# Masked attention over 8192 rows: the low-part products of the weighted sums through Strassen's scheme, features on the partitions

### Which function is being tuned?

```python
Qn = cos_normalize(x @ Wq.T)            # x: 8192 x 256, Wq and Wk: 128 x 256
Kn = cos_normalize(x @ Wk.T)
att = softmax(where(adj > 0, Kn @ Qn.T, NEG), axis=1)   # adj: 8192 x 8192, int32
prop = att @ x                          # kept where the row of adj has an entry, else x
out = layernorm(x + 0.5 * prop + 0.5 * x)
```

### What does the change do?

In blocks 1 to 15 the features move to the partitions: tiles of 128 features are the weights, and the exponentials of 512 rows stream. The high features by `ph` and by `pl` are plain products (`direct`, eight of 512 columns in a step). The low features by `ph` go through Strassen's scheme in Winograd's form on 2 x 2 pieces: `strassen` has seven products of 256 columns where the plain scheme has eight. The sums of features that it needs (`t_sums`) are made once in block 0; the sums of exponentials (`s_sums`, four fp16 additions of 512 elements on each partition for two steps) are made on VectorE all through. At the end of a block the seven products are added up (`add_uv`, `add_up`), the result is transposed back on TensorE (`to_rows`, eight transposes into a buffer of scores, so that the scores of step 9 come behind the weighted sums of that step), and copied (`copy_z`). The row work stands in steps 9 to 15 of the next block; the scaling of x and the last step of the norm move from VectorE to ScalarE. Block 0 has the features on the partitions too, with plain products. The last block's tail has the same additions and transposes, in one piece.

```diff
-        xc = sb("xc", [P, N // P, 2 * D], FP16)
+
+
+        xh = sb("xh", [P, N // P, D], FP16)
+        xf = sb("xf", [P, STEPS, 7, P], FP16)
...
+        sums = xt[:].rearrange("p a h c -> p (a h c)").bitcast(FP16)\
+                    .rearrange("p (e w k c) -> p e w k c", e=2, w=2, k=4)
+
+        z = acc_s[:, 2:4, :].rearrange("p a (t d) -> p (a t) d", d=D)
...
-                        act.wait_ge(acc_ready, (TB - 1) * (i - 1) + t + 1)
+                for a in range(TB):
+                    if a < TB - 1:
+                        act.wait_ge(acc_ready, (TB - 1) * (i - 1) + a + 1)
                     else:
                         act.wait_ge(av_done, STEPS * (i + 1))
-                    nc.scalar.copy(acc_s[:, t, :], acc[:, t, :]).then_inc(acc_copied, 1)
+                    nc.scalar.copy(acc_s[:, a, :], acc[:, a, :]).then_inc(acc_copied, 1)
+
+            def copy_z(i):
+                act.wait_ge(z_ready, i + 1)
+                if isinstance(i, int) and i == 0:
+
+                    for u in range(2):
+                        act.wait_ge(k_stored[u], 16 * (BLOCKS // 2 - 1))
+                nc.scalar.copy(z.rearrange("p t d -> p (t d)"), sc[:, 0].rearrange("p a n -> p (a n)")).then_inc(z_copied, 1)
...
+            def scale_x(i):
+                act.wait_ge(x_factor, i + 1)
+                act.wait_ge(x_loaded, LOAD * (i + 1))
+                act.wait_ge(y_free, LOAD * (i + 1))
+                if isinstance(i, int) and i == 0:
+
+                    act.wait_ge(x_lo, STEPS)
+                for t in range(TB):
+                    nc.scalar.mul(y[:, t, :], x_row[:, t, :], x_fac[:, t:t + 1]).then_inc(x_scaled, 1)
+
+            def norm_rows(i):
+                act.wait_ge(rstd_ready, i + 1)
+                for t in range(TB):
+                    nc.scalar.activation(y[:, t, :], y[:, t, :], ACT.Identity, bias=shift[:, t:t + 1],
+                                         scale=rstd[:, t:t + 1]).then_inc(y_done, 1)
...
                         pack(n0 + CHUNK_STEPS * c, c % 2, s % CHUNK_STEPS)
-                    if isinstance(m0, int) and m0 == 0 and s == LAG - 1:
+                    if e == LAG - 1:
                         if isinstance(i, int) and i == 1:
...
                         else:
                             copy_acc(i - 1)
+                    if e == E_ROWS + 1:
+                        scale_x(i - 1)
+                    if e == E_ROWS + 7:
+                        norm_rows(i - 1)
             turns(act, turn, last_apart=True)
             high(TOTAL - 1, (TOTAL - 1) % EB)
+            act.wait_ge(last_m, 1)
+            nc.scalar.copy(acc_s[:, 2:4, :], acc[:, 2:4, :]).then_inc(last_copied, 1)
+            act.wait_ge(last_d, 2)
+            nc.scalar.copy(acc_s[:, 1, :], acc[:, 1, :]).then_inc(last_copied, 1)
             act.wait_ge(x_loaded, LOAD * BLOCKS)
...
+            def t_sums(g):
+
+
+                dve.wait_ge(av_done, TURN * (g + 1))
+                b11, b12, b21, b22, t2, t3, t4 = [xf[:, TURN * g:TURN * (g + 1), k, :] for k in range(7)]
+                nc.vector.tensor_tensor(t3, b22, b12, ALU.subtract).then_inc(t_made, 1)
+                dve.wait_ge(t_made, 4 * g + 1)
+                nc.vector.tensor_tensor(b12, b12, b11, ALU.subtract).then_inc(t_made, 1)
+                dve.wait_ge(t_made, 4 * g + 2)
+                nc.vector.tensor_tensor(t2, b22, b12, ALU.subtract).then_inc(t_made, 1)
+                dve.wait_ge(t_made, 4 * g + 3)
+                nc.vector.tensor_tensor(t4, b21, t2, ALU.subtract).then_inc(t_made, 1)
+
+            def s_sums(n, s):
+
+                base = 2 * (n - 2) - 2 * STEPS
+                if isinstance(n, int) and n == STEPS + 2:
+
+                    dve.wait_ge(projected, STEPS)
+
+                dve.wait_ge(av_done, n - 4)
+                dve.wait_ge(hi_done, n)
+                slot = (s - 2) % EB
+                two = ph[:, slot:slot + 2, :].rearrange("p w (u r c) -> p w u r c", u=STEP, r=2)
+                a11, a12, a21, a22 = two[:, :, 0, 0, :], two[:, :, 1, 0, :], two[:, :, 0, 1, :], two[:, :, 1, 1, :]
+                s1, s2, s3, s4 = [sums[:, slot // 2, :, k, :] for k in range(4)]
+                nc.vector.tensor_tensor(s1, a21, a22, ALU.add).then_inc(s_made, 1)
+                nc.vector.tensor_tensor(s3, a11, a21, ALU.subtract).then_inc(s_made, 1)
+                dve.wait_ge(s_made, base + 2)
+                nc.vector.tensor_tensor(s2, s1, a11, ALU.subtract).then_inc(s_made, 1)
+                dve.wait_ge(s_made, base + 3)
+                nc.vector.tensor_tensor(s4, a12, s2, ALU.subtract).then_inc(s_made, 1)
+
+
+            m1, m6, m7, m5 = acc_s[:, 2, 0:D], acc_s[:, 2, D:2 * D], acc_s[:, 3, 0:D], acc_s[:, 3, D:2 * D]
+            upper = slice(0, P - 1)
+
+            def add_uv(i):
                 dve.wait_ge(acc_copied, TB * (i + 1))
-                sums = acc_s[:, :, DF]
-                nc.vector.tensor_scalar(half_m[:], sums, 0.0, 0.5, ALU.is_gt, ALU.mult).then_inc(fin, 1)
-                nc.vector.tensor_scalar(r_max[:], sums, 1e-30, None, ALU.max).then_inc(fin, 1)
+                nc.vector.tensor_tensor(m6, m1, m6, ALU.add).then_inc(c_added, 1)
+                dve.wait_ge(c_added, ADDS * (i - 1) + 1)
+                nc.vector.tensor_tensor(m7, m6, m7, ALU.add).then_inc(c_added, 1)
+                dve.wait_ge(c_added, ADDS * (i - 1) + 2)
+                low = acc_s[:, 0, :].rearrange("p (r c) -> p r c", r=2)
+                nc.vector.tensor_tensor(low, low, acc_s[:, 2:4, 0:D], ALU.add).then_inc(c_added, 1)
+
+            def add_up(i):
+                high_half = acc_s[upper, 1, :].rearrange("p (r c) -> p r c", r=2)
+                nc.vector.tensor_tensor(high_half, high_half, m5[upper].unsqueeze(1).to_broadcast([P - 1, 2, D]), ALU.add)\
+                  .then_inc(c_added, 1)
+                dve.wait_ge(c_added, ADDS * (i - 1) + 4)
+                u_v = acc_s[upper, 2:4, :].rearrange("p a c -> p (a c)")[:, D:3 * D]
+                nc.vector.tensor_tensor(acc_s[upper, 1, :], acc_s[upper, 1, :], u_v, ALU.add).then_inc(c_added, 1)
...
+            def row_prop(i, tiles):
+                dve.wait_ge(fin, chained(i, 5))
+                for t in tiles:
+
+                    dve.wait_ge(x_scaled, TB * i + t + 1)
+                    nc.vector.scalar_tensor_tensor(y[:, t, 0:DF], z[:, t, 0:DF], r_half[:, t:t + 1], y[:, t, 0:DF],
                                                    ALU.mult, ALU.add).then_inc(fin, 1)

...
+                    e = m0 + s if isinstance(m0, int) else STEPS
+                    one = isinstance(i, int) and i == 1
+                    if s % 2 == 0 and not (one and e == 0):
+                        s_sums(n, s)
+                    if e == LAG:
+                        if one:
+                            t_sums(STEPS // TURN - 1)
+                        else:
+                            add_uv(i - 1)
+                    if e == LAG + 1 and not one:
+                        add_up(i - 1)
+                    if e == E_ROWS + 1:
+                        row_factors(i - 1)
+                    if e in (E_ROWS + 2, E_ROWS + 3):
+                        row_prop(i - 1, range(2 * (e - E_ROWS - 2), 2 * (e - E_ROWS - 1)))
+                    if e in (E_ROWS + 4, E_ROWS + 5):
+                        row_stats(i - 1, range(2 * (e - E_ROWS - 4), 2 * (e - E_ROWS - 3)))
+                    if e == E_ROWS + 5:
+                        row_moments(i - 1)
             turns(dve, turn, last_apart=True)
             low(TOTAL - 1, (TOTAL - 1) % EB)

-
+            s_sums(TOTAL, 0)
+
+
+            dve.wait_ge(last_copied, 1)
+            nc.vector.tensor_tensor(m6, m1, m6, ALU.add).then_inc(last_add, 1)
+            dve.wait_ge(last_add, 1)
+            nc.vector.tensor_tensor(m7, m6, m7, ALU.add).then_inc(last_add, 1)
+            dve.wait_ge(last_add, 2)
+            nc.vector.tensor_tensor(m6, m6, m5, ALU.add).then_inc(last_add, 1)
+            nc.vector.tensor_tensor(m5, m7, m5, ALU.add).then_inc(last_add, 1)
+            dve.wait_ge(last_add, 4)
+            dve.wait_ge(last_d, 1)
+            nc.vector.tensor_tensor(acc_s[:, 0, :].rearrange("p (r c) -> p r c", r=2),
+                                    acc[:, 0, :].rearrange("p (r c) -> p r c", r=2),
+                                    acc_s[:, 2:4, 0:D], ALU.add).then_inc(last_c, 1)
+            dve.wait_ge(last_copied, 2)
+            above = acc_s[upper, 1, :].rearrange("p (r c) -> p r c", r=2)
+            nc.vector.tensor_tensor(above, above, acc_s[upper, 2:4, D:2 * D], ALU.add).then_inc(last_c, 1)
...
+            def strassen(m, s, first, last_step):
+
+                slot = s % EB
+                def low(k):
+                    return xf[:, bass.ds(m, 1), k, :].rearrange("p a c -> p (a c)")
+                a11, a21, a12, a22 = [ph[:, slot, D * k:D * (k + 1)] for k in range(4)]
+                s1, s2, s3, s4 = [sums[:, slot // 2, slot % 2, k, :] for k in range(4)]
```

(188 more changed lines are left out.)

91 lines of the change are left out of this document (32 added, 59 removed).

### What did one profiled run look like?

How to read it: one execution, slowest core, us unless ns; L and a number is a source line. 1 busy time by engine, 2 the same in 40 slices (tenths; PEclk the granted TensorE clock), 3 DMA queues, 4 the chain that set the end, 5 groups by cost and what they waited for, 6 DMA issues and landing times.

```text
span 2095.2 us, 38809 instructions
## 1 busy us (share of the span) xinstructions
PE 2072.3 (99%) x12160; PEld 1212.9 (58%) x12160; DVE 1568.2 (75%) x1915; ACT 1577.9 (75%) x1727; POOL 135.4 (6%) x123
## 2 busy tenths in 40 slices
PE   7999999999999999999999999999999999999998
PEld 5777555555555555555555555555555555555676
DVE  6888877768686776867768686776868677686776
ACT  6777777777777777777777777777777777777775
POOL 4455000000000000000000000000000000000000
PEclk9999999999999999999999999999999999999999
DMA  9777866767667676766767666676766767676673
GB/s 191 196 187 186 167 140 131 166 136 156 134 142 156 131 163 138 156 131 140 160 126 165 140 150 136 140 162 130 158 140 133 156 136 163 131 156 140 137 151 65
DMA packets 557398, 310.16 MB, mean 148 GB/s; under 512 B 20272, under 2 KB 545584, under 8 KB 557360
## 3 DMA queue, kind: packets, MB, share of 16 engines
q1 hardware_dynamic: 556624, 309.15, 68.7%
q10 hardware_dynamic: 736, 0.52, 0.1%
HBM read 297.53 MB, written 12.06 MB: 148 GB/s over the span
## 4 chain that ended last, share of the span: by engine, by line
PE 97%; DMA 1%; DVE 1%; issue 0%; ACT 0%; SPq 0%; POOL 0%; POOLq 0%; DVEq 0%; ACTq 0%
PE acc L732 37%; PE acc L733 19%; PE sc L701 10%; PE sc L700 10%; PE sc L699 10%; PE acc L674 3%; PE acc L744 1%; PE acc L743 1%; PE acc L745 1%; PE acc L718 1%; PE acc L722 1%; PE acc L720 1%; PE acc L686 1%; DMA k_split<-acc_s 0%; DMA raw<-adj 0%
## 5 line engine op out<-in xcount | busy, mean ns | idle before, releaser
L732 PE MATMUL acc<-xc,ph 128*128 (+1 forms) x3584 | 1189.0, 379 | 1.9 <-ACT acc_s L366 1.9
L471 DVE SCALAR_TENSOR_TENSOR ex<-mask,ex 128x1024 f32<-128x1024 int8 x512 | 646.2, 1262 | 480.7 <-ACT ex L357 478.8
L733 PE MATMUL acc<-xc,pl 128*128 (+1 forms) x3584 | 976.9, 273 | 0.0
L357 ACT ACTIVATE ex<-sc 128x1024 f32<-128x1024 f32 x512 | 524.7, 1025 | 461.1 <-PE sc L701 460.1
L477 DVE TENSOR_TENSOR pl<-ex,ph 128x1024 f16<-128x1024 f32 x512 | 624.8, 1220 | 0.0
L732 PEld LDWEIGHTS acc<-xc,ph 128*128 128x128 f16 x3584 | 350.6, 98 | 425.5 <-issue 2.3
L346 ACT ACTIVATE packed<-raw 128x1024 int8<-128x1024 int32 x512 | 542.5, 1060 | 1.7 <-DMA raw<-adj 1.7
L352 ACT CAST ph<-ex 128x1024 f16<-128x1024 f32 x512 | 531.7, 1038 | 0.4 <-DVE ex L471 0.4
L733 PEld LDWEIGHTS acc<-xc,pl 128*128 128x128 f16 x3584 | 350.7, 98 | 87.8
L699 PE MATMUL sc<-kk,qh 128*128 (+1 forms) x1024 | 388.1, 379 | 0.0
L700 PE MATMUL sc<-kk,qh 128*128 (+1 forms) x1024 | 388.1, 379 | 0.0
(11 more groups left out here) (75 smaller groups left out, 789.2 us busy)
## 6 DMA issues: line engine op xcount, KB each, us to landing
raw<-adj SPq DMA_DIRECT2D x1024, 256.0 KB, 4.6
x_row<-x SPq DMA_DIRECT2D x96, 128.0 KB, 3.7
xt<-x_t SPq DMA_DIRECT2D x15, 512.0 KB, 5.9
out<-y SPq DMA_DIRECT2D x60, 128.0 KB, 3.9
y<-x SPq DMA_DIRECT2D x32, 128.0 KB, 2.7
k_split<-acc_s SPq DMA_DIRECT2D x14, 256.0 KB, 5.3
kk<-k_split SPq DMA_DIRECT2D x14, 256.0 KB, 4.2
xt<-x_t SPq DMA_DIRECT2D x2, 256.0 KB, 4.1
```

The costliest lines, as they stand in the source:

```text
L357: nc.scalar.activation(ex[:, s % EB, :], sc[:, (s + 1) % 2].rearrange("p a n -> p (a n)"), ACT.Exp, scale=1.0 / SCALE ** 2).then_inc(exp_d ...
L471: nc.vector.scalar_tensor_tensor(both, mask[:, slot, :, STEP * pair:STEP * (pair + 1)].rearrange("p n a -> p a n"), 0.0, both, ALU.is_gt, ...
L732: nc.tensor.matmul(acc[:, t, :], ph[:, slot, cols], x_both, start=(first and u == 0), stop=False)
L733: last = nc.tensor.matmul(acc[:, t, 0:D], pl[:, slot, cols], x_hi_u, start=False, stop=(stop and u == STEP - 1))
```

### What were the times without the change?

| | us |
|---|---|
| median of 3 executions | 2097.57 (2097.18 to 2097.84) |
| profiled execution, its own time | 2096.97 |
| its span | 2095.2 |
| TensorE matmuls, busy | 2072.3 (99%) |
| VectorE, busy | 1568.2 (75%) |
| ScalarE, busy | 1577.9 (75%) |
| chain of waits, share of TensorE | 97% |
| granted TensorE clock, mean | 0.999 |

### Did it help?

New time over old: 1.0732, so slower.

| | before | after |
|---|---|---|
| median, us | 2097.38 | 2250.70 (2249.52 to 2251.88, 4 executions) |
| span of the profiled execution | 2095.2 | 2250.1 |
| TensorE busy | 2072.3 (99%) | 2099.4 (93%) |
| VectorE busy | 1568.2 (75%) | 1918.0 (85%) |
| ScalarE busy | 1577.9 (75%) | 1643.5 (73%) |

The kernel became slower by 153 us: the ratio is 1.0732, with a 95% interval of 1.0714 to 1.0751.

A forecast was written before the change was run, and what follows sets the result against it. The prediction took TensorE to bound the kernel, at 3.90 us a step. It summed 2097.6 - 56 (matmuls) + 17 (transposes) + 5 (tail) + 65 (stalls behind VectorE) = 2128 us, with a range of 2065 to 2175.

The forecast's parts named there:

- the sum 2097.6 - 56 + 17 + 5 + 65 = 2128 us: Whole kernel: time before, less matmul savings, plus transposes, longer tail and VectorE's stalls of TensorE; chance of slower 0.58.
- TensorE saves 0.12 us in each of 480 steps, 56 us.: TensorE's matmuls in each step: eight products of 512 columns and seven of 256 take 2.48 us instead of 2.60.
- Eight transposes cost 1.2 us a block, and the tail 5 us.: TensorE's transposes in each block, 17 us in all; the 5 us for the longer tail was a guess.
- Two fp16 elements go through VectorE at once, about 1.5 us for the four additions.: VectorE's sums over two steps: 7.1 us in all, waits included, fitting on average; held likelier than 2.4 us.
- The rival: VectorE at L477's rate: 8.0 us where TensorE needs 7.55, about 2270 us with row work; held less likely, no separate chance.
- VectorE is full in steps 3 to 14: Each block: some 7 us of row work and additions fall there; VectorE's lag stalls TensorE directly.
- These stalls: TensorE's stalls behind VectorE's lag in each block: estimated at 4.3 us a block, 65 us in all.
- The way to the other side: VectorE absorbs row work in its slack: 2097.6 - 56 + 17 + 5 = 2064 us; chance of faster 0.36.

### Why was the prediction wrong: the direction was right, the price of late sums was put at less than half?

The main cause: TensorE stands and waits for sums of exponentials that VectorE delivers too late. With VectorE making the sums but the products not waiting for them, the kernel took 2121.6 us; with the wait, 2250.7 us. These 129 us are the price of lateness. Counted by the starts of TensorE's matmuls over fourteen blocks, in which the two kernels differ by 123 us, about 65 us are longer waits, 28 us half clock and 30 us small gaps at the ends of steps. VectorE's load for the sums costs 35 us more (2121.6 against 2086.2 us with the sums left out), and everything else in the change gains 11 us (2086.2 against 2097.4). The three make up the 153 us.

Point by point, against the sum 2097.6 - 56 + 17 + 5 + 65 = 2128 us:

- *TensorE saves 0.12 us in each of 480 steps, 56 us.* Held. A step without a stop takes 3.785 us; before it took 3.90. That is 0.115 x 480 = 55 us.
- *Eight transposes cost 1.2 us a block, and the tail 5 us.* Held: 1.05 us a block, and the stretch behind the last copy of the accumulators grew from 128.1 to 141.9 us, 13.8, of which a block's own growth is 9.5 and the tail's 4.3.
- *Two fp16 elements go through VectorE at once, about 1.5 us for the four additions.* Held: 0.42 us for 512 elements, and 1.59 us from the first addition to the next mask. The Trainium skill, "VectorE: DVE Perf Modes", section "The perf-mode tier table", gives a 16-bit tensor_tensor twice the fp32 rate; this trace points the same way, with 0.42 us against 0.69 us for an addition of 512 fp32 elements, a ratio of 1.6 in whole durations.
- *The rival: VectorE needs 2.4 us for the four additions, bounds the kernel, and the time is about 2270 us.* It lay nearest to the measured 2250.7 us, but by coincidence: the additions took 1.59 us, VectorE was busy for 85% of the span, and the same work on it took 2121.6 us when no product waited for it.
- *VectorE is full in steps 3 to 14, the sums have less than half a microsecond of distance to their products, and the displaced scores of step 9 leave VectorE idle, so it stalls TensorE.* The mechanism was right as far as it went: the stops stand before the products of steps 5, 7 and 11, inside that stretch, and of 15 and 17, right behind it. About half of the longest stop came from a second chain, through ScalarE, that it did not have (below).
- *These stalls are worth 4.3 us a block, 65 us in all.* This is the step that failed. TensorE's waits for the last addition come to 103 us by the list of waits, 7 us a block, and two terms were not in the sum at all. From the longest stop on, the granted clock was 0.50, 1.2 GHz, for a while in each of the 15 blocks, and the mean over the span was 0.980 after 0.999: 29 us lost in the matmuls that ran at that clock, an estimate. And at the ends of steps 16 to 31 TensorE showed small gaps of 0.15 to 0.8 us, 2 us a block, some 30 us. The whole price of sums on VectorE, load included, was 2250.7 - 2086.2 = 164 us, where 65 had been forecast; no row stood behind the 4.3 us.
- *Block 0* was left out of the sum: the first copy of accumulators in block 2 starts 16.8 us later than before (362.3 against 345.5), 9.5 of it block 1, so 7 us belong to block 0. With the sums of exponentials left out it is still 6 us, so these are not the cause; what is was not tested.
- *The way to the other side, 2064 us, if TensorE never waits.* With the sums left out it came to 2086 us. Of the 22 us between, 6 are block 0's and 12.6 are short waits for the low parts, one in each block; the rest is not assigned.

Why was the stop in step 11 so long? Two chains feed it. With the transposes and their copy left out and the scores of step 9 in their old place it fell from 4.41 to 2.00 us (2186.5 us in all). With the scaling of x on ScalarE one step later it fell to 1.97 us, because ScalarE no longer waited 1.62 us for VectorE's factors and then scaled for 1.70 us ahead of the exponential of step 10. The forecast had the first chain and missed the second. In that last run the total stayed at 2250.0 us, since the norm on ScalarE then waited 3.02 us for GpSimd and made a new stop of 3.34 us.

That lateness rather than the amount of work decides is shown a second way: with the four additions moved ahead of the low part's subtraction in VectorE's order, the same instructions took 2168.9 us, 82 us less. And the wait as an instruction is innocent: with the wait kept, for sums of four steps earlier that the products did not use, the kernel took 2119.4 us.

Open stays what the stops alone would cost with the clock held: the parts of the 129 us are read from the traces, and no run held one and freed the other.

### What carries over to other kernels?

Fewer columns on a full engine are worth only what the helpers can deliver in time: here the scheme saves 55 us of matmuls, and even with the sums of exponentials left out the kernel gained only 11 us. Before a precomputation is moved to an engine with a busy share of 75%, look not only at the average but at the distance between producer and consumer in the fullest steps. With half a microsecond of it a delay on ScalarE became a stop of TensorE (1.62 us of waiting and 1.70 us of scaling ahead of one exponential were worth 2.4 of the 4.41 us), and putting the producer 1.14 us sooner in its own engine's order gave back 82 us. Count the wait's companions too: half clock around a long stop and small gaps in the queue cost about as much here, some 58 us, as the longer waits themselves, 65 us.

### What did the runs show of the hardware?

- The granted clock fell to 0.50 at 1072.2 us, some 3 us into a stop of 4.41 us, and came back at 1079.0 us, 5.6 us after the matmuls had started again. The Trainium skill, "TensorE: Matmul & The Clock Gate", Part 1 (the HAM clock gate), says that an idle TensorE is throttled to half rate; the fall at 1072.2 us agrees. With the transposes left out the clock fell once 0.6 us after the matmuls had started again, at 1043.8 us. The stop's length alone did not decide here. Matmuls at half clock stood behind the stop of 4.41 us in all 15 blocks, behind one of 3.34 us (scaling moved) in twelve of 15, behind one of 3.28 us (sums made earlier) in eleven, behind one of 2.00 us (transposes left out) in two, and behind one of 1.97 us (scaling moved) in none.
- Gaps of TensorE of 0.15 to 0.8 us at the ends of steps 16 to 31, about 2 us a block, appear in the changed kernel, with the transposes left out and with the scaling moved. They are absent with the sums left out, with a wait that is always fulfilled, and also with the sums made 1.14 us sooner, where 68.7 us of stops remained. So they go with sums that come late in these very steps, and not with the stops; how they come about is not shown.
